# Graph attention: each group's second pass beside the next group's first pass

## The diff under test

The first two stages become one. Every engine but GpSimd and TensorE walks `staggered`: group 0's first pass, then for each further group one older unit's second pass and one newer unit's first pass in turn, and what is left of either, then the last group's second pass. How many turns there are is worked out on the chip beside the other bounds (`meet`). MAX and DEN are settled group by group. GpSimd's gathers keep their order, and the 25 gathers into ATT come behind them. Loaded and stored tiles are separate ones. The third stage is skipped by every engine where no unit lies beyond CAP.

```diff
+            def staggered(eng, first, second, start=None, after_first=None, after_second=None):
...
+                with eng.Fori(fb[0], fb[1]) as w:
+                    first(0, w, G, (16 * G) * w + 16 * G)
+                with eng.Fori(0, lone) as v:
+                    first(0, nc.s_assert_within(v + fb[1], 0, unit_hi[1] - 1), 1, 16 * v + (16 * G) * fb[1] + 16)
+                if after_first:
+                    after_first(0)
+                for g in range(1, NGRP + 1):
+                    here = 0 if g == 1 else g
+                    lo, up = pb[here], pb[here + 1]
+                    m = meet[g]
+                    if g < NGRP:
+                        mine = fb[g + 1] - fb[g]
+                        with eng.If(0 < m):
+                            with eng.Fori(0, m) as j:
+                                second(g - 1, nc.s_assert_within(lo + j, 0, CAP - 1), G, lambda *aside, g=g, j=j: first(
+                                    g, *first_at(g, j), *aside))
+                        with eng.If(m < mine):
+                            with eng.Fori(m, mine) as j:
+                                first(g, *first_at(g, j))
+                        with eng.If(m < up - lo):
+                            with eng.Fori(m, up - lo) as j:
+                                second(g - 1, nc.s_assert_within(lo + j, 0, CAP - 1), G, None)
+                    else:
+                        with eng.If(lo < up):
+                            with eng.Fori(lo, up) as u:
+                                second(g - 1, u, G, None)
+                    if g == 1:
+                        with eng.If(pb[1] < pb[2]):
+                            with eng.Fori(pb[1], pb[2]) as u:
+                                second(0, u, 1, None)
+                        up = pb[2]
+                    if after_second:
+                        after_second(g - 1, up)
+                    if g < NGRP:
+                        if after_first:
+                            after_first(g)
...
                 @block.sync
+                    def second(g, u, n, also):
+                        for p in range(NPAIR):
+                            sp.wait_ge(kept_out[p], 32 * u + 64)
+                            sp.sem_inc(marker, 1)
+                        for free, mine, table, there, width in (
+                                (scored_free, scored, kept_scores, scored_in, SW),
+                                (kept_free, kept, kept_rows, kept_in, D)):
+                            for p in range(NPAIR):
+                                sp.wait_ge(free[p], u + 1)
...
                 @block.gpsimd
+                    sweep(pool, lambda g, u, n, w, in_: gather_unit(
+                        pool, u, n, t_rows, slot, rows, slots_in, rows_in, rows_free, marker))
+                    for t in range(NTILE):
+                        pool.indirect_dma_start(ATT[:, t, :], None, attr_tab,
...
                 @block.vector
+                    def second(g, u, n, also):
+                        s.restart()
+                        chains = zip_longest(*[pair(g, u, n, p) for p in range(NPAIR)])
+                        for _ in chains:
+                            pass
+                        if also:
+                            also()
+                    def settle(g):
...
+                    def take(g, units):
+                        s.restart()
+                        dve.wait_ge(closed, g + 1)
+                        dve.wait_ge(added, units * NPAIR + NPAIR)
...
+                    staggered(dve, first, second, after_first=settle, after_second=take)
...
+            def beyond_cap(eng):
+                return eng.If(0 < bounds(eng, CB + NGRP, 1, [0], [hi[NGRP]])[0])
```

More of the change, by code:

```diff
@@ L1841, in pair_memory @@
             return pairs, [pairs[q // 2][:, q % 2] for q in range(RB)], slot, slots_in, rows_in, rows_free, marker
[L1843 to L1970, removed]
-                    sweep(dve, body)
-                    s.restart()
-                    s.link(dve.tensor_copy(MX[:, :, :, 0, :], MAX[:]))
-                    s.link(dve.tensor_scalar(MAX[:], DEN[:], 0.0, None, ALU.is_equal))
-                    s.link(TT(DEN[:], DEN[:], MAX[:], ALU.add))
-                    s.link(dve.reciprocal(DEN[:], DEN[:]))
-                    s.link(TT(MX[:, :, :, 1, :], DEN[:],
-                              imp[:].unsqueeze(1).unsqueeze(3).to_broadcast([P, NTILE, T, H]), ALU.mult))
@@ L2003, in weights @@
             s.need(t)
-        attr_turned = gather_sem("attr_turned")
-        for again in (False, True):
-            next_stage()
-            with ExitStack() as c1:
-                if again:
-                    pairs, rows, slot, slots_in, rows_in, rows_free, marker = pair_memory(c1, TW)
-                    sc = sb("sc", [P, G2, HK], F32, c1)
-                    al = sb("al", [P, G2, H], F32, c1)
-                else:
-                    pairs = [sb(f"kept{p}", [P, G2, D], F32, c1) for p in range(NPAIR)]
-                    small = [sb(f"kept_small{p}", [P, G2, SW], F32, c1) for p in range(NPAIR)]
-                    kept_in, small_in, kept_free, small_free = (
-                        [sem(f"{name}{p}", c1) for p in range(NPAIR)]
-                        for name in ("kept_in", "small_in", "kept_free", "small_free"))
-                prod = [sb(f"wprod{i}", [P, G2, T, HK], F32, c1) for i in range(2)]
-                sel = [sb(f"sel{i}", [P, G2, 2 * H], F32, c1) for i in range(2)]
-                wgt = [sb(f"wgt{i}", [P, G2, H], F32, c1) for i in range(2)]
-                wrow = [sb(f"wrow{i}", [P, G2, D], F32, c1) for i in range(2)]
-                acc = psum("acc", [P, 2, 1024], c1)
-                own, exp_in, exp_out, weighted, added, closed, summed = (
-                    sem(n, c1) for n in ("own", "exp_in", "exp_out", "weighted", "added", "closed", "summed"))
-                if again:
-                    parts = [[(CB + g, G)] for g in range(NGRP)]
-                    hi = [max(n - CAP, 0) for n in unit_hi]
-                else:
-                    parts = [[(BB, G), (BB + 1, 1)]] + [[(BB + 1 + g, G)] for g in range(1, NGRP)]
@@ new lines, in add_pair, with close_sums, first_at, _ @@
+        def add_pair(pe, acc, row, n):
+            add_rows(pe, acc, row[:, 0:n], n)
+            return add_rows(pe, acc, row[:, n:2 * n], n)
+        def close_sums(pe, acc):
+            return pe.matmul(acc[:, 5 * P:6 * P], ident[:], zeros[:, 0:P], start=True, stop=True, skip_group_check=True)
+        next_stage()
+        with ExitStack() as c1:
+            pairs, rows, slot, slots_in, rows_in, rows_free, marker = pair_memory(c1, TW)
+            keep = [sb(f"keep{p}", [P, G2, D], F32, c1) for p in range(NPAIR)]
+            small = [sb(f"small{p}", [P, G2, SW], F32, c1) for p in range(NPAIR)]
+            prod = sb("prod", [P, G2, T, HK], F32, c1)
+            sc = sb("sc", [P, G2, HK], F32, c1)
+            al = [sb(f"alpha{p}", [P, G2, H], F32, c1) for p in range(NPAIR)]
+            pen = [sb(f"pen{p}", [P, G2, T], F32, c1) for p in range(NPAIR)]
+            cand = sb("cand", [P, G2, T, H], F32, c1)
+            top = sb("top", [P, G, T, H], F32, c1)
+            mnew = sb("mnew", [P, G, T, H], F32, c1)
+            ex = sb("ex", [P, 3 * G, T, H], F32, c1)
+            MAX = sb("MAX", [P, NTILE, T, H], F32, c1)
+            DEN = sb("DEN", [P, NTILE, T, H], F32, c1)
+            kept = [sb(f"kept{p}", [P, G2, D], F32, c1) for p in range(NPAIR)]
+            scored = [sb(f"scored{p}", [P, G2, SW], F32, c1) for p in range(NPAIR)]
+            wprod = [sb(f"wprod{i}", [P, G2, T, 2 * H], F32, c1) for i in range(NPAIR)]
+            sel = [sb(f"sel{i}", [P, G2, 2 * H], F32, c1) for i in range(NPAIR)]
+            wgt = [sb(f"wgt{i}", [P, G2, H], F32, c1) for i in range(NPAIR)]
+            wrow = [sb(f"wrow{i}", [P, G2, D], F32, c1) for i in range(NPAIR)]
+            acc = psum("acc", [P, 2, 1024], c1)
+            own, exp_in, exp_out, blank, copied, wexp_in, wexp_out, weighted, added, closed, summed = (
+                sem(n, c1) for n in ("own", "exp_in", "exp_out", "blank", "copied", "wexp_in", "wexp_out", "weighted",
+                                     "added", "closed", "summed"))
+            kept_out, kept_in, scored_in, kept_free, scored_free = (
+                [sem(f"{name}{p}", c1) for p in range(NPAIR)]
+                for name in ("kept_out", "kept_in", "scored_in", "kept_free", "scored_free"))
+            attr_turned = gather_sem("attr_turned")
+            def staggered(eng, first, second, start=None, after_first=None, after_second=None):
+                fb = bounds(eng, FB, NGRP + 1, [0, *range(1, NGRP + 1)], unit_hi)
+                lone = bounds(eng, LONE, 1, [1], [unit_hi[1]])[0]
+                hi = [min(n, CAP) for n in (unit_hi[0], *unit_hi[1:2], *unit_hi[1:])]
+                pb = bounds(eng, BB, len(hi), [0] * len(hi), hi)
+                meet = bounds(eng, MB, NGRP + 1, [0] * (NGRP + 1), [CAP] * (NGRP + 1))
```

(294 more changed lines are left out.)

128 lines of the change are left out of this document (6 added, 122 removed).

## The program it belongs to

```python
xt = einsum('ni,tio->tno', x, W)                     # 4 edge types
xi, xj = xt[et, dst], xt[et, src]                    # 4 heads of 32
alpha = einsum('ehk,k->eh', leaky_relu(einsum('ehd,khd->ehk', concat(xi, xj), att), 0.2), pk)
seg = et * N + dst
m = segment_max(alpha, seg)
a = exp(alpha - m[seg])
denom = segment_sum(a, seg)
msg = xj * (a / denom[seg]) * edge_importance[et]
out = segment_sum(msg, dst) + x @ W[0] + bias
```

## The kernel as it stood

| | before |
|---|---|
| median of 3 runs (lowest to highest) | 2884.32 us (2877.21 to 2887.64) |
| profiled execution: its own time, span | 2882.36 us, 2880.5 us |
| VectorE busy | 1977.1 us (69%) |
| GpSimd busy | 1236.6 us (43%) |
| TensorE busy, granted clock | 801.9 us (28%), 0.65 of full |
| attention gathers `pair<-t_tab,slot` | 492, 480.6 us busy |
| stores `kept_rows<-keep`, loads `kept<-kept_rows` of 640 KB | 50 and 48 |
| first pass, from its first gather to its last VectorE operation | 1864 to 2546 us of the span |
| second pass, from its first VectorE operation to its last product | 2558 to 2763 us |
| VectorE's first operation behind the third stage | 2782 us |

### Profiler output for the unedited kernel

The page is one execution under the profiler, slowest core; times in us unless marked ns, Lnnn a source line. Parts: engine busy times, 40 slices in busy tenths (PEclk is TensorE's granted clock), DMA queues, the critical chain, the costliest instruction groups (busy, mean ns, idle before and its releaser), DMA issues. The chain is left out here.

```text
span 2880.5 us, 28920 instructions
## 1 busy us (share of the span) xinstructions
PE 801.9 (28%) x4791; PEld 479.3 (17%) x4791; DVE 1977.1 (69%) x8485; ACT 621.7 (22%) x2101; POOL 1236.6 (43%) x1371
## 2 busy tenths in 40 slices
PE   1205888898801100202020201400000000036744
PEld 0102333464401100202020200300000000013324
DVE  7847888655524888898989898545545454566775
ACT  0412323100001332344444441011111111100002
POOL 2030111250055662666666550377577777740003
PEclk9856888899955555556565655855555555568877
DMA  1001111254425121525272540334344455554510
GB/s 37 0 2 43 69 69 69 93 193 143 134 43 130 44 43 16 135 46 134 46 134 46 133 42 28 129 101 118 78 115 119 115 100 118 114 147 149 174 59 27
DMA packets 220094, 254.78 MB, mean 88 GB/s; under 512 B 93937, under 2 KB 179256, under 8 KB 219980
## 3 DMA queue, kind: packets, MB, share of 16 engines
q0 software_dynamic: 46128, 86.06, 15.8%
q1 hardware_dynamic: 148284, 128.16, 15.1%
q10 hardware_dynamic: 25568, 39.33, 3.8%
HBM read 181.45 MB, written 72.01 MB: 88 GB/s over the span
## 5 line engine op out<-in xcount | busy, mean ns | idle before, releaser
L1201 POOL DMA_INDIRECT rows<-m_tab,slot x502 | 488.8, 974 | 349.8 <-issue 247.3
L1201 POOL DMA_INDIRECT pair<-t_tab,slot x492 | 480.6, 977 | 187.4 <-issue 142.9
L695 PE MATMUL sum_ps<-split,adj 128*128 128x384 bf16 x1875 | 344.9, 350 | 22.4 <-DVEq L706 12.1
L1300 PE MATMUL acc<-attr_rows,hot 128*32 128x128 f32 x1000 | 80.0, 293 | 660.0 <-issue 383.6
L1336 ACT ACTIVATE us<-O,ab 128x128 f32<-128x128 f32 x492 | 155.7, 390 | 406.6 <-DVEq L1449 406.6
L695 PEld LDWEIGHTS sum_ps<-split,adj 128*128 128x128 bf16 x1875 | 195.7, 105 | 168.3 <-issue 61.6
L1924 DVE COPY small<-pair 128x40 f32<-128x40 f32 (+1 forms) x54 | 10.4, 193 | 298.3 <-DMA pair<-t_tab,slot 294.3
L1229 PE MATMUL acc<-zeros,ident 128*128 128x512 f32 x20 | 13.5, 763 | 710.6 <-issue 710.6
L1300 PEld LDWEIGHTS acc<-attr_rows,hot 128*32 128x32 f32 x1000 | 75.8, 118 | 664.1 <-issue 661.1
L930 DVE TENSOR_SCALAR key_hot<-iota_k,edge_col 128x275 bf16<-128x275 f16 x600 | 180.1, 300 | 0.0
L1311 ACT ACTIVATE dot_prod<-dot_prod 128x128 f32<-128x128 f32 x532 | 157.1, 296 | 86.4 <-DVE dot_prod L1368 86.4
(11 more groups left out here) (360 smaller groups left out, 2762.7 us busy)
## 6 DMA issues: line engine op xcount, KB each, us to landing
adj<-adj_tab SPq DMA_DIRECT2D x42, 800.0 KB, 4.3
attr_rows<-in_edge_attr_dram SPq DMA_DIRECT2D x100, 320.0 KB
kept_rows<-keep ACTq DMA_DIRECT2D x50, 640.0 KB
kept<-kept_rows SPq DMA_DIRECT2D x48, 640.0 KB
adj_tab<-adj SPq DMA_DIRECT2D x25, 800.0 KB, 3.3
rows<-m_tab,slot POOLq DMA_INDIRECT x502
pair<-t_tab,slot POOLq DMA_INDIRECT x492, 2.6
kept_scores<-small ACTq DMA_DIRECT2D x50, 40.0 KB
```

The lines of the kernel that those rows point to most:

```text
L695: mm = pe.matmul(out, lhs[:, h, :], split[:, h].rearrange("p a d -> p (a d)"), start=h == 0, stop=h == NTILE - 1)
L1201: pool.indirect_dma_start(rows[q][:, k, :], None, table, bass.IndirectOffsetOnAxis(ap=slot[q][:, k:k + 1], axis=0)).then_inc(rows_in[q], 16)
L1300: mm = pe.matmul(acc[m * BLK:(m + 1) * BLK, g % 2, k * P:(k + 1) * P], hot32[:, k, m, c, :], attr_rows[:, k * QT + m, c, :], start=c == 0, ...
```

## A guess before measuring

GpSimd's gathers were to stay the limit; with the added costs the tail would start near 2670 instead of 2782 us. 2884 - 112 + 5 gave about 2777, with less at the joins 2770 us; range 2720 to 2830.

## Timing with the edit

New time over old: 0.9619, so faster.

| | before | after |
|---|---|---|
| median (lowest to highest) | 2882.2 us (2877.21 to 2887.64, 4 runs) | 2771.94 us (2768.19 to 2777.72, 4 runs) |
| ratio, 95% interval | | 0.9619 (0.9594 to 0.9644) |
| profiled execution: its own time, span | 2882.36, 2880.5 us | 2768.19, 2766.4 us |
| first gather of the first pass to VectorE's last operation on it | 1864.4 to 2545.9: 681.5 us | 1863.4 to 2625.3: 761.9 us |
| from there to the next stage's first VectorE operation | 236.3 us (2782.2) | 41.4 us (2666.7) |

The account below looks back on a forecast made before the run.

Parts of the forecast that it names:

- A second unit fits into a turn, with GpSimd still the limit: First pass: second unit's 7.5 us of VectorE work fits beside a first unit's 22 of 25.8 us, some 2 to spare.
- Gathers dearer beside the second pass, 27 us: First pass: gathers take 1189 ns beside the second pass against 977 beside the first, so 27 us over 18 units.
- The price of 1.5 us a unit: Extra gather time per unit when second-pass work runs beside it, from 1189 against 977 ns a gather.
- Late loads, 15 us: Loads of 655 KB twice a unit, beside stores as large, come late and cost 15 us.
- Group joins, 30 us: Where groups meet, VectorE does left-over and small units, take and settle before releasing rows: some 30 us.
- The closing remark: End of the sum: with less at the joins, 2770 us instead of about 2777 us.
- The end: After the first pass: stage ends near 2660, third shrinks to 10 us, tail starts near 2670 instead of 2782.
- The last group's second pass with its take: End of the merged stage: the last group's four second units follow alone, 40 us with its take.
- what was left of the third stage: Between merged stage and tail: the empty third stage shrinks from 21 us to 10 us.
- the slower clock in the tail: Tail: 5 us added for a slower TensorE clock.

## Review

### Why the prediction was right

It said 2770 us, and the kernel takes 2771.94 us (2882.2 before). The main cause is the one it named: second-pass work of an older group runs in the time in which VectorE would wait for GpSimd's gathers. GpSimd's 20 gathers set the pace of a first-pass unit, VectorE is idle for half of that time, and most of the second pass fits into the idle half. With that order alone taken back, all other edits kept, the kernel took 2862.1 us, so 90 us of the gain come from the overlap; the other edits give 18 us (2880.6 us before, in the same comparison), by the traces some 10 us each for the stage join and the third stage. That the figure was met within 2 us is luck: the joins of groups cost more than was put down for them, the late loads, the end of the stage and the tail less.

Term by term (a unit is four edges of every node of a group; a turn is one older unit's second pass with one newer unit's first pass behind it; at a join the units of one group end and those of the next begin: there `take` adds the older group's sums to the result and `settle` closes the newer group's maximum and sum):

- **A second unit fits into a turn, with GpSimd still the limit.** It does. In the turns GpSimd's gathers follow one another with 0.30 us between them, but for two waits for slots in one turn, although a newer unit's first rows now mostly lie ready before VectorE comes to them.
- **Gathers dearer beside the second pass, 27 us.** Measured 25 us (505.3 against 480.6 us busy). The prediction took the price from the mean of 25 other gathers that ran beside the second pass before the change, 1189 ns, and gave no cause. That trace already held it: 11 of the 25 overlapped VectorE's product of kept rows and weights and took 1.48 us on average, the other 14 took 0.96. The price of 1.5 us a unit was 0.21 us on some seven gathers; the runs show 0.45 us on some three, so the term fits though its parts don't. The cause is VectorE's product: 0.95 us became up to 1.97 us for a gather beside it. With the weights kept in PSUM instead of SBUF, and no other edit, the gathers took 970 ns on average instead of 1027 and the kernel 2745.0 us, 27 us less. The Trainium skill, SBUF — State Buffer, "Who interferes with whom", says that a VectorE instruction with two SBUF inputs contends with a GpSimd instruction that reads SBUF, because its second input comes through the shared read interface. By that rule, the trace agrees, as each gather takes its row numbers from the SBUF tile `slot`: 1.40 us on average beside a product with two SBUF inputs, 0.95 us beside a product with one. The same section of the Trainium skill reports a probe in which a `tensor_tensor`, the operation that this product is, did not stall a DMA that GpSimd issues; here it did, and the measurement decides.
- **Late loads, 15 us.** Without the loads of the kept rows the kernel took 2758.8 us, 13 us less. But the way was another than late data: VectorE waited 0.9 us for the kept rows in all. Gathered rows came in later: VectorE had the last pair's rows 15.6 us behind the end of the last gather, 13.0 before the change and 12.0 without the loads. GpSimd's waits for its own slots grew from 2.6 to 10.5 us. By what way the loads do this stays open.
- **Group joins, 30 us: too small.** GpSimd waited 26.9, 7.3 and 17.8 us for free rows at the three joins, 52 us, and 44 us more for rows than before in all. The prediction named the right work, left-over units, small ones of a single tile, `take` and `settle`, but gave no working for its size. At the first join VectorE worked 34 us (a left-over unit, three small ones, `take`, `settle`, the next second unit) before it came back to the rows that GpSimd waited for. At the third, a left-over unit stood too, and `take` waited 5.9 us for TensorE; with the order undone it waited 4.7 us for the same group. TensorE's granted clock was 0.63 on average over the turns, between its two levels of 1.2 GHz (0.50, before in this pass, with TensorE idle) and 2.4 GHz, and 0.85 in the second pass alone, so little of that wait goes with the clock. The closing remark, less at the joins and so 2770 instead of 2777 us, was wrong: they cost more.
- **The end.** The last group's second pass with its take was put at 40 us and took 37; what was left of the third stage was put at 10 us and took 4.3; the slower clock in the tail was put at 5 us, and the tail took 1.4 us longer (99.7 against 98.3 us) at a granted clock of 0.66 against 0.69. These errors offset the joins: 2777 us, plus 8 for a first pass that grew by 80 us instead of 72, less 3, 6 and 4, is 2772 us. The profiled execution, from which these terms are read, took 2768.2 us: the prediction started from a time before that was 2 us longer and rounded the end of the stage up by 2.

So of 24 full and three small units of second work that stood in 206 us, 18 went into turns, two and the small ones stand at joins, and four follow alone. The gain is 110 us and not the whole of it, because gathers in the turns are held up by the product and the work at the joins is largely waited for.

### What to carry to other kernels

When work moves into an engine's idle time, count that time per turn, and price apart what comes at the seams, where no idle time is left for it: at the first join 34 us of VectorE's work cost GpSimd 26.9 us of waiting. Price the moved work by how its neighbours fare beside it, here the gathers beside the product, and look for the operand that does it: two small weight tiles moved from SBUF to PSUM gave back 27 us. A run that undoes the order alone and keeps every other edit tells the overlap's worth from that of the rewrite around it.

### What the runs showed of the hardware

A 128x1280 f32 product on VectorE takes 1.49 us whether its second operand lies in SBUF or in PSUM, but a gather that GpSimd issues beside it takes 1.40 us on average and up to 1.97 us in the first case (54 gathers) and 0.95 us in the second (64 gathers). This is not the DMA engines' load: with the rows' loads left out the gathers still took 1026 ns on average. DMA engines at a busy share of 0.55 in the turns, 0.47 before, did not delay the kept rows (0.9 us of waiting in all).
